# The attention loop of a retention and mixture-of-experts kernel, rewritten as a pipeline over three chunks

**Trace summary.** The page is one execution under the profiler, slowest core; times in us unless marked ns, Lnnn a source line. Parts: engine busy times, 40 slices in busy tenths (PEclk is TensorE's granted clock), DMA queues, the critical chain, the costliest instruction groups (busy, mean ns, idle before and its releaser), DMA issues.

```text
span 279.5 us, 4572 instructions
## 1 busy us (share of the span) xinstructions
PE 218.3 (78%) x1586; PEld 159.9 (57%) x1586; DVE 139.8 (50%) x431; ACT 76.3 (27%) x182; POOL 130.4 (47%) x156
## 2 busy tenths in 40 slices
PE   8599749876979797859987779797859789789700
PEld 2378536644466565548774668576646657467500
DVE  1932897999984847434313031322221433323696
ACT  2040301210201010203303044625420844512610
POOL 2042132186842657450774647464746434440471
PEclk9689986999799997977997979799989999999975
DMA  6949999000000020770189822123313212618912
GB/s 185 398 165 366 425 431 438 16 2 0 1 2 1 0 59 0 278 306 20 40 312 425 302 87 94 54 88 90 96 56 113 71 38 72 215 66 258 341 58 94
DMA packets 15702, 42.35 MB, mean 152 GB/s; under 512 B 2485, under 2 KB 10938, under 8 KB 14016
## 3 DMA queue, kind: packets, MB, share of 16 engines
q1 hardware_dynamic: 11792, 32.64, 31.1%
q0 software_dynamic: 3456, 8.92, 9.8%
q10 hardware_dynamic: 432, 0.50, 0.7%
HBM read 34.71 MB, written 7.86 MB: 152 GB/s over the span
## 4 chain that ended last, share of the span: by engine, by line
PE 48%; DVE 29%; another core or an unknown queue 7%; issue 6%; ACT 4%; POOL 2%; DMA 2%; ACTq 0%; DVEq 0%; POOLq 0%
PE bank L1320 12%; DVE x_sb L1100 4%; DVE w_mem L923 4%; PE bank L1494 4%; PE bank L1333 4%; PE bank L1184 3%; PE bank L1337 2%; PE bank L1288 2%; DVE w_mem L767 2%; PE bank L1261 2%; DVE w_mem L771 2%; PE bank L1199 2%; PE bank L1176 2%; DMA x_sb<-x_dram 2%
## 5 line engine op out<-in xcount | busy, mean ns | idle before, releaser
L1320 PE MATMUL bank<-xb_mem,w_mem 128*128 128x128 f32 x384 | 54.1, 296 | 9.7 <-DVE h_mem L971 6.4
L1320 PEld LDWEIGHTS bank<-xb_mem,w_mem 128*128 128x128 f32 x384 | 50.2, 209 | 12.6 <-issue 8.8
L676 POOL DMA_INDIRECT y_rows<-y_mem,codes x36 | 36.3, 1008 | 42.0 <-DVE y_mem L977 33.5
L969 DVE TENSOR_TENSOR h_mem<-h_mem,bank 128x128 f32<-128x128 f32 x32 | 9.2, 287 | 70.5 <-ACT h_mem L527 45.6
L668 POOL DMA_INDIRECT xg_mem<-xn_rows,codes x36 | 35.3, 980 | 10.4 <-issue 9.8
L645 POOL TENSOR_SCALAR w_mem<-w_mem,cst 128x256 f32<-128x256 f32 x16 | 14.6, 925 | 43.5 <-ACT w_mem L500 32.7
L923 DVE TENSOR_TENSOR w_mem<-bank,w_mem 128x512 f32<-128x512 f32 x32 | 20.5, 682 | 12.6 <-PE bank L1199 12.6
L526 ACT ACTIVATE h_mem<-bank 128x128 f32<-128x128 f32 x32 | 8.9, 279 | 47.1 <-PE bank L1320 30.9
L1199 PE MATMUL bank<-w_mem 32*128 32x256 f32 x128 | 18.1, 399 | 2.6 <-DVE w_mem L923 2.6
L1333 PE MATMUL bank<-w_mem,h_mem 128*128 128x256 f32 x64 | 18.3, 413 | 1.9 <-DVE y_mem L977 1.9
L977 DVE COPY y_mem<-bank 128x256 f32<-128x256 f32 x36 | 13.8, 420 | 12.0 <-PE bank L1337 3.8
(11 more groups left out here) (150 smaller groups left out, 349.1 us busy)
## 6 DMA issues: line engine op xcount, KB each, us to landing
w_mem<-w_exp_dram SPq DMA_DIRECT2D x3, 3456.0 KB, 22.0
w_mem<-w_exp_dram SPq DMA_DIRECT2D x7, 1152.0 KB, 7.4
w_mem<-y_rows SPq DMA_DIRECT2D x8, 512.0 KB, 7.5
x_sb<-x_dram SPq DMA_DIRECT2D x4, 256.0 KB, 5.6
w_mem<-w_qkvg_dram SPq DMA_DIRECT2D x2, 512.0 KB, 7.5
w_mem<-decay_dram SPq DMA_DIRECT2D x1, 1024.0 KB, 9.7
xn_rows<-w_mem SPq DMA_DIRECT2D x2, 512.0 KB, 3.1
xnt_rows<-w_mem SPq DMA_DIRECT2D x1, 1024.0 KB, 4.9
```

Of the source, the lines that this page charges most:

```text
L676: nc.gpsimd.indirect_dma_start(y_rows, bass.IndirectOffsetOnAxis(ap=codes[:, c, 1:2], axis=0), ysb[:, k % YRING, :], None, bounds_check=RO ...
L1320: last = nc.tensor.matmul(ps_gu[j][:, m * P:(m + 1) * P], w[:, o:o + P], xbT[:, p % 2, (2 * g + j) * P:(2 * g + j + 1) * P], start=(g == 0 ...
```

**Timings so far.**

| what | value |
|---|---|
| time, median of 3 runs | 282.79 us (280.52 to 287.73) |
| the profiled execution's own time | 281.66 us |
| its span | 279.5 us |
| TensorE busy | 218.3 us (78%) |
| TensorE loading weights | 159.9 us (57%) |
| VectorE busy | 139.8 us (50%) |
| GpSimd busy | 130.4 us (47%) |
| ScalarE busy | 76.3 us (27%) |
| granted TensorE clock, mean | 0.907 |
| chain that ended last | TensorE 48%, VectorE 29%, unknown queue 7% |

**Computes.**

```python
def _L0_attn_ref(x, wq, wk, wv, wg, wo, ln_w, ln_b):      # B, S, D, H = 2, 512, 256, 16
    q, k, v = (proj(wq), proj(wk), proj(wv))
    attn = jnp.einsum('bhid,bhjd->bhij', q, k) * SCALE
    ...
    scores = attn * (decay * causal)[None]
    y = jnp.einsum('bhij,bhjd->bhid', scores, v)
    y = y.transpose(0, 2, 1, 3).reshape(bsz, seq_len, dim)
    y = _layernorm(y, ln_w, ln_b)
    g = jax.nn.silu(x @ wg.T)
    return y * g @ wo.T

def _L0_ffn_ref(x, router_w, router_b, gate_w, up_w, down_w, ...):   # I, E, K = 192, 32, 4
    top_vals, top_idx = jax.lax.top_k(xf @ router_w.T + router_b, K)
    rw = jax.nn.softmax(top_vals, axis=-1) * SCALE
    ...
    return (routed + shared).reshape(b, s, h)

xn = _layernorm(x)
return x + _L0_attn_ref(xn, ...) + _L0_ffn_ref(xn, ...)
```

**Change tried.** The scores of a turn go at once to four PSUM banks, as one batch on four row tiles of TensorE. The transposed outputs are copied out of PSUM by ScalarE, VectorE computes only their moments, the factor and the shift, and ScalarE normalises them. A chunk's output is transposed and normalised one turn behind its scores and transposed back and projected two turns behind. The products for the state move a turn later. The matmuls of the routing write into the bank of the queries and keys. The last chunk's outputs are transposed and normalised in expert step 0, and units 0 and 1 of the experts are both computed there. The rest of the diff changes buffers and semaphores.

```diff
-        ps_s = [ps_s0, ps_s1]
-
-        ps_xt, ps_gu, ps_dn, ps_og, ps_ot = [ps_qk, ps_vg], [ps_sg, ps_s0], [ps_s1, ps_y], ps_tr, ps_po
+        ps_s = [ps_s0, ps_s1, ps_sg, ps_tr]
+
+        ps_xt, ps_gu, ps_dn, ps_og, ps_ot = [ps_qk, ps_vg], [ps_s0, ps_s1], [ps_sg, ps_tr], ps_y, ps_po
...
+            def take_output_tokens(t):
+                act.wait_ge(yt_ps, t + 1)
+                nc.scalar.copy(ytok[:, t % 2, :], ps_y[:, D:2 * D]).then_inc(ytok_sb, 1)
+
+            def normalise_output(t):
+
+                act.wait_ge(nm_sb, t + 1)
+                if t >= 2:
+                    act.wait_ge(z_sb, t - 1)
+                nc.scalar.activation(yn[:, t % 2, :], ytok[:, t % 2, :], ACT.Identity, scale=yrstd[:, t % 2:t % 2 + 1],
+                                     bias=shift_y[:, t % 2:t % 2 + 1]).then_inc(yn_sb, 1)
...
 
             take_features(0)
-            take_projections(0)
+            take_queries_keys(0)
+            take_values_gate(0)
             for u in range(1, NT // 2):
                 take_features(u)
             for t in range(NT):
+                if t >= 1:
+                    take_output_tokens(t - 1)
                 if t + 1 < NT:
-                    take_projections(t + 1)
-                if t == NT - 1:
+                    take_queries_keys(t + 1)
+                else:
                     take_pair_tokens(0)
+                if t >= 2:
+                    take_transposed(t - 2)
                 if t >= 1:
-                    take_transposed(t - 1)
-                if t == NT - 1:
-                    gate_unit(0)
+                    normalise_output(t - 1)
+                if t + 1 < NT:
+                    take_values_gate(t + 1)
+                else:
+                    take_pair_tokens(1)
+                take_outputs(t)
                 if t == 0:
                     act.wait_ge(soft_in, 1)
                     nc.scalar.activation(ex[:, :, :], ex[:, :, :], ACT.Exp).then_inc(soft_ex, 1)
-                take_outputs(t)
...
             mask_queries(0)
+            spread_values(0)
             for t in range(NT):
-                spread_values(t)
                 if t + 1 < NT:
                     mask_queries(t + 1)
+                    spread_values(t + 1)
                 if t >= 1:
                     gate_output(t - 1)
...
-            def normalise_output(t, between=()):
-                dve.wait_ge(yt_ps, t + 1)
-                step(nc.vector.bn_stats(ystats[:, :], ps_y[:, D:2 * D]))
+            def output_moments(t):
+
+                s = slice(t % 2, t % 2 + 1)
+                dve.wait_ge(ytok_sb, t + 1)
+                step(nc.vector.bn_stats(ystats[:, :], ytok[:, t % 2, :]))
                 step(nc.vector.bn_aggr(ymv[:, :], ystats[:, :]))
-                inverse_sqrt(yrstd[:, :], ymv[:, 1:2], var[:, 0:1], newton[:, 0:1], half_v[:, 0:1], between)
-                if t >= 2:
-                    dve.wait_ge(z_sb, t - 1)
-                nc.vector.tensor_scalar(yn[:, t % 2, :], ps_y[:, D:2 * D], ymv[:, 0:1], yrstd[:, :],
-                                        ALU.subtract, ALU.mult).then_inc(yn_sb, 1)
+                inverse_sqrt(yrstd[:, s], ymv[:, 1:2], var[:, 0:1], newton[:, 0:1], half_v[:, 0:1])
+                nc.vector.scalar_tensor_tensor(shift_y[:, s], ymv[:, 0:1], -1.0, yrstd[:, s], ALU.mult, ALU.mult
+                                               ).then_inc(nm_sb, 1)
...
             for t in range(NT):
-                decay_scores(t, 0)
-                decay_scores(t, 1)
+                for r in range(HG // 2):
+                    decay_scores(t, r)
+                if t == 0:
+                    take_logits()
+                if t % CPB > 0:
+                    update_state(t - 1)
+                if t >= 1:
+                    output_moments(t - 1)
+                if t == T_RANK:
+                    take_ranks()
+                    assign_slots()
+                if t == T_RANK + 1:
+                    weigh_choices()
+                    one_hot_positions()
+                if t == T_RANK + 2:
+                    one_hot_blocks()
+                if t == T_INVERT:
+                    take_inverse()
+                    make_codes()
+                if t == T_EXPERT:
+                    take_block_experts()
+                if t >= 2:
+                    add_residual(t - 2)
                 if t % CPB < CPB - 1:
                     decay_keys(t)
                 if t == 0:
-                    take_logits()
-                if t >= 1:
-                    normalise_output(t - 1)
-                decay_scores(t, 2)
-                decay_scores(t, 3)
-                if t == T_RANK:
-                    take_ranks()
-                if t == T_INVERT:
-                    take_inverse()
-                if t == T_EXPERT:
-                    take_block_experts()
-                if t == 0:
                     choose_experts()
-                if t % CPB < CPB - 1:
-                    update_state(t)
-                if t == T_RANK:
-                    assign_slots()
-                if t == T_RANK + 1:
-                    one_hot_positions()
-                if t == T_RANK + 2:
-                    one_hot_blocks()
-                if t + 1 == NT:
-                    multiply_unit(0)
-                if t == T_RANK:
-                    weigh_choices()
-                if t == T_INVERT:
-                    make_codes()
-                if t >= 1:
-                    add_residual(t - 1)
-            normalise_output(NT - 1)
+
+            def finish_attention(s):
+                if s == 0:
+                    output_moments(NT - 1)
+                    add_residual(NT - 2)
+                if s == 2:
+                    add_residual(NT - 1)
+
             for s in range(PAIRS + 1):
-                expert_step(s, (lambda: add_residual(NT - 1)) if s == 2 else None)
+                expert_step(s, lambda: finish_attention(s))
...
-            def scores(t, half):
-
-
-                if half == 0:
-                    pe.wait_ge(q_ready, 3 * (t + 1))
-                if t + half > 0:
-                    pe.wait_ge(sc_sb, 4 * t + 2 * half)
+            def scores(t):
+
+
+                pe.wait_ge(q_ready, 3 * (t + 1))
+                if t >= 1:
+                    pe.wait_ge(sc_sb, 4 * t)
                 for g in range(KT):
-                    for b in range(2):
-                        rows = slice(CT * (2 * half + b), CT * (2 * half + b + 1))
+                    for r in range(HG // 2):
+                        rows = slice(CT * r, CT * (r + 1))
                         q = qeo[rows, t % 2, :].rearrange("p (a n) -> p a n", a=2)[:, :, g * P:(g + 1) * P]
-                        last = nc.tensor.matmul(ps_s[b][:, 2 * g * P:2 * (g + 1) * P],
+                        last = nc.tensor.matmul(ps_s[r][:, 2 * g * P:2 * (g + 1) * P],
                                                 qk[rows, t % 2, (KT + g) * P:(KT + g + 1) * P],
                                                 q, start=True, stop=True)
                         if g == KT - 1:
                             last.then_inc(sc_ps, 1)
 
             def transpose_keys(t):
+                if t == 0:
+                    pe.wait_ge(lg_sb, 1)
+                if t >= 2:
+                    pe.wait_ge(res_sb, t - 1)
+                need(pe, st_sb, states_before(t))
                 for g in range(KT):
-                    last = nc.tensor.transpose(ps_tr[:, g * P:(g + 1) * P],
+                    last = nc.tensor.transpose(ps_po[:, g * P:(g + 1) * P],
                                                qk[:, t % 2, (KT + g) * P:(KT + g + 1) * P], ident)
                 last.then_inc(kt_ps, 1)
 
             def route(t):
 
-                if t >= 1:
-                    pe.wait_ge(yn_sb, t)
+                pe.wait_ge(qk_sb, t + 2)
                 if t == T_RANK:
                     route_ranks()
                 if t == T_INVERT:
                     route_inverse()
                 if t == T_EXPERT:
                     pe.wait_ge(eid_in, 1)
-                    nc.tensor.matmul(ps_y[0:1, D:D + P], eid[:, :], ident[:, :], start=True, stop=True).then_inc(eid_ps, 1)
+                    nc.tensor.matmul(ps_qk[0:1, 0:P], eid[:, :], ident[:, :], start=True, stop=True).then_inc(eid_ps, 1)
+
+            def chunk_products(t):
+                pe.wait_ge(kt_sb, states_before(t) + 1)
+                pe.wait_ge(vg_sb, 2 * (t + 1))
+                for g in range(KT):
+                    last = nc.tensor.matmul(ps_po[:, g * P:(g + 1) * P], ktok[:, g * P:(g + 1) * P],
+                                            v[:, t % 2, g * P:(g + 1) * P], start=True, stop=True)
+                last.then_inc(pr_ps, 1)
 
             def from_state(t):
-                if t == T_RANK:
-                    pe.wait_ge(rank_sb, 1)
-                if t == T_INVERT:
-                    pe.wait_ge(inv_sb, 1)
-                if t == T_EXPERT:
```

(123 more changed lines are left out.)

10 lines of the change are left out of this document (3 added, 7 removed).

**Predicted.** VectorE bounds turns 0 to 3; in later turns one chain crosses unfilled engines. Savings of 4, 6 and 1 us, less 1.5 for the expert stage, give 9.5 us: 273.5 us, between 267 and 280.

**Effect.** Faster: a run takes 2.5% less time than it did.

| what | before | after |
|---|---|---|
| time, median of 10 runs each | 282.08 us (280.23 to 290.87) | 274.01 us (273.0 to 276.75) |
| ratio after to before, 95% interval | | 0.975 (0.971 to 0.979) |
| span of the profiled execution | 279.5 us | 270.2 us |
| TensorE, VectorE, ScalarE, GpSimd busy | 218.3, 139.8, 76.3, 130.4 us | 208.3, 138.1, 83.2, 132.7 us |

A forecast was written before the change was run, and what follows sets the result against it.

The forecast's parts named there:

- a reserve: Expert stage: should start earlier and keep its length; 1.5 us taken off the saving for what does not shift with it.
- The early turns: Turns 0 to 3, bounded by VectorE: 45.4 us less 1.6, about 47.5 instead of 51.3 us, 4 us saved.
- hand-overs: Time added to an engine's busy time: a few us over the early turns, about 1 us in late turns.
- The late turns: Three turns after the early ones: TensorE's 10.8 less 1.1 plus about 1 us, 10.7 instead of 12.8, 6 us saved.
- The scores at once: Scores on four row tiles side by side instead of two batches of about 1.13 us: 1.1 us less of TensorE.
- The pass moved to ScalarE: Normalising pass, 544 ns a turn, leaves VectorE for ScalarE, which is far from full; early turns lose 1.6 us.
- The last turn: 18.7 us turn: last normalisation lies beside the first expert units but still holds up VectorE's second unit; 1 us saved.
- The expert steps: Expert stage after the turns: starts earlier and should keep its length, since gathers and late weights shift with it.
- The strongest way to the other side: Turns: ScalarE stuck behind the late normalisation, turns stay at 12.8 us, early ones win nothing: 283 us; slower had 0.07.

**Why the prediction was right.**

**The main cause.** The kernel took 274.01 us in place of 282.08 (2.5% less by the ratio) because a chunk's normalisation, gate and projection have a turn to spare, so that no engine waits in order inside a turn for the chain that crosses all of them: VectorE's wait in front of the residual sum fell from 10.0 us in three turns to 0.3. With that slack undone, and the rest of the change kept, the wait was 9.6 us again (for 5.4 of them the profile names no releaser) and the kernel took 288.2 us, more than before the change. How much of the 288.2 is the slack and how much the new arrangement's own waits stays open; that nothing of the gain is left without the slack is what it shows.

The scores in one batch are worth about as much on top of it: with two batches, and only work between them, the kernel took 277.66 us, 1.1% less than the kernel before (0.5 to 1.6%). So about 1.4 points of the 2.5% go with the single batch, by the two intervals between 0.7 and 2.1, and the rest remains without it. In the forecast the single batch was 1.1 us in each of three turns, 3.3 of 9.5 us. That the products for the state come a turn later, and that the routing uses another bank, no run takes back by itself.

**That the total came out within 0.5 us is in part luck.** The forecast saved 9.5 us and the medians differ by 8.1; the base of the forecast, 283 us (273.5 and 9.5), lay 0.9 us above the later median. Inside the sum, a loss in the last turn that was not seen stands against late turns that gained more than forecast and a reserve that was not needed.

**The early turns: 4 us forecast, 3.7 measured.** The prediction took VectorE's busy time in turns 0 to 3 as the bound, less the normalising pass, plus hand-overs: 47.5 us. They took 47.54, with VectorE busy 40.89 (45.43 before). More than half of that drop is work that lies in turn 4 now, as the next point shows, and VectorE's idle time was 6.7 us where the sum had 3.7; the length came out right although its parts did not. The match is chance as well: a kernel that differs only in the order of the score passes, and took the same 274 us, needed 50.16 us for these turns and 11.73 for turn 4. Turns 0 to 4 together went from 63.9 to 60.4 us, and to 61.9 in that kernel. With the slack undone they took 52.47 us, so their gain seems to hang on it too.

**The late turns: 6 us forecast, 6.6 measured, but not evenly.** The step was that each of turns 4 to 6 would take about 10.7 us, bounded by TensorE. Turns 5 and 6 took 9.34 and 9.66, with TensorE busy 9.05 and 8.61; turn 4 took 12.83 and gained nothing. There VectorE was busy 11.11 us against 8.59 before: it still had the end of a one-hot product and a residual sum to do from turn 3, and the codes of the routing of its own. So the average was right, and in turns 5 and 6 the reason as well. In turn 6 TensorE's busy time fell by 2.8 us, of which the scores are 1.1; the granted clock, 0.87 before and 1.00 after, was not in the sum (the projection of values and gate took 2.60 us there before, behind a wait of 1.69 us for the normalisation, and 1.88 after). The hand-overs, taken as 1 us a turn, were 0.3 and 1.0 us there.

**The scores at once: 1.1 us of TensorE a turn forecast, 1.0 measured.** They cost TensorE 18.1 us before and 10.3 after, 7.8 over eight turns. The prediction's 1.13 us for a batch of 8 passes is these 18.1 us over 16 batches; the working beside it, passes of 399 ns two side by side, would give 1.6. The Trainium skill, in "TensorEngine Tiling (Array Packing)", section "Key Properties", says that tiles run independently and in parallel; the traces agree, with 8 passes on two row tiles in 1.13 us and 16 passes on four in 1.15:

```profile
101.52 1.13 PE L1199 MATMUL bank<-w_mem 32*128 32x256 f32 x8
```

```profile
93.95 1.15 PE L1238 MATMUL bank<-w_mem 32*128 32x256 f32 x16
```

The first line is of the kernel before, the second of the kernel after. What the prediction left out is that the decays also come sooner: with two batches VectorE waited 4.8 us in turns 5 and 6 for the scores, with one 1.3 us.

**The pass moved to ScalarE: counted as 1.6 us of the early turns, worth less.** With the normalisation back on VectorE the kernel took 274.63 us, 0.6 more, within the uncertainty. ScalarE's own pass is 600 ns, VectorE's was 544, but ScalarE has the room.

**The last turn: 1 us gain forecast, 1.8 us loss measured.** This is the step that failed: the path of the last turn. The prediction saw the last normalisation and missed the gathered tokens: the change puts the transposes of the second pair of token blocks into turn 7, in front of an output projection and of the products with the values. The loop reaches them earlier than before, while GpSimd issues its gathers only behind a gate; TensorE stood 3.55 us, and the 5.30 us of work that followed ran at a granted clock of 0.54. With only these transposes moved behind the second expert unit the kernel took 268.77 us, 5.2 less, and the stretch took 17.94 us, 2.1 under the kernel before: without this wait the forecast gain of 1 us is there. About 2 us of it came back in the expert steps of the one trace of that run.

**The expert steps kept their length, as forecast.** From the first down projection to the shared expert they took 111.71 us before and 111.96 after, so what the loop gains reaches the end. The prediction held back 1.5 us for this stage; it was not needed there, and it made up for about half of the 2.8 us by which the last turn was missed.

**The strongest way to the other side did not come.** It was that ScalarE, in order, would take values and outputs only behind the late normalisation, and that the turns would stay at 12.8 us. ScalarE did wait for VectorE's factor, 20.8 us over its eight passes, but TensorE had the next chunk's projections to do meanwhile, and turns 5 and 6 ended on TensorE's work.

**What to carry to other kernels.**

When no engine is full in a turn and one chain crosses all of them, look for the instruction at which an engine waits in order for work of the same turn (here 10.0 us in three turns before a residual sum), and give that chain a turn of slack. Making its parts shorter then pays as well; in the one arrangement without the slack that was tried here it did not. After such a change, go through every place where the faster engine meets a transfer or an engine with its own pace, and put the consumer behind work that is ready: the transposes of one pair of blocks, ahead of their gather, cost 5.2 us here by the medians, more than half of what the whole change gained. A bound on busy time gives a good sum over several turns, but work moves between neighbouring turns, so check it against each turn, and in more than one trace, before trusting its reason.

**What the runs showed of the hardware that was not expected.**

The order of the row tiles inside one batch of scores makes no difference: in turn 5 the 16 passes took 1.15 us with the four row tiles in rotation and 1.16 with two tiles first and two after.

A GpSimd instruction became several times longer while VectorE ran a product of two tensors in SBUF. The multiplication of the queries by their decay takes 0.64 us in most turns; in turn 2 it took 4.47 us, beside a one-hot product of VectorE of 4.42 us, and in turn 3 2.35 us beside one of 2.15 us. From the timelines of GpSimd and of VectorE after the change:

```profile
35.61 0.64 POOL L680 TENSOR_TENSOR w_mem<-w_mem,cst 128x256 f32<-128x256 f32 x1
...
55.47 4.47 POOL L680 TENSOR_TENSOR w_mem<-w_mem,cst 128x256 f32<-128x256 f32 x1
...
69.37 2.35 POOL L680 TENSOR_TENSOR w_mem<-w_mem,cst 128x256 f32<-128x256 f32 x1
```

```profile
55.03 4.42 DVE L912 TENSOR_TENSOR xg_mem<-cst,w_mem 128x4096 bf16<-128x4096 f32 x1
...
69.07 2.15 DVE L917 TENSOR_TENSOR xb_mem<-cst,w_mem 128x1920 bf16<-128x1920 f32 x1
```

Both times GpSimd's instruction ends 0.5 us behind VectorE's. The Trainium skill, in "GPSIMD Engine Reference", section "Key points", says that GpSimd shares its SBUF interfaces with VectorE and contends with VectorE's instructions that have two inputs in SBUF; these rows agree. No run here takes the contention away, so that it is the cause is argued and not shown.
